# Mamba block and expert block on one token tile per core: the MLP input product in f32r, folded squares, one transpose of the own tokens, and another order of work and loads

### What does this kernel compute?

```python
x = L0_attn_x                                   # 4 x 256 x 256
xn = layernorm(x)
# s: Mamba-2 with residual, then a gated MLP with residual
h = mamba2(rmsnorm(xn, ln1_w), ...)             # z, x, B, C, dt projections; conv of 4 taps; scan; gate; rmsnorm; out_proj
x1 = xn + h
hh = rmsnorm(x1, ln2_w) @ mlp_in_w.T            # 256 -> 2 x 1024
s = x1 + (silu(hh[..., :1024]) * hh[..., 1024:]) @ mlp_out_w.T
# g: 8 routed experts (top 2 by sigmoid score, scaled by 2.5) and one shared expert
g = silu(moe(xn, gate_w, exp_wg, exp_wu, exp_wd, shared_wg, shared_wu, shared_wd))
return x + s * g
```

### Which lines change?

- The MLP input product is computed in f32r: ScalarE makes a high part of each quarter of mi (over the expert weights, which are done with), VectorE the low part (over mi itself) and both parts of x1; TensorE does three products of 512 columns in place of one.
- The squares of g are folded from 512 to 128 columns on VectorE ahead of the sum on TensorE, for the two of four blocks that reach it: two products in place of eight.
- Only xr is transposed. Its own half is also stored without the ln1 scale (xrawT) and feeds the experts and the router; the ratio of the two norms is applied later as one factor per token. The router's eight columns are in the dt product of the own tokens. xn is computed later, for the residual alone.
- ScalarE scales the last four tiles of wo too; GpSimd fills 128 columns of the dummy operand in place of VectorE's 512; 13 dummy products run ahead of the tokens, not 10.
- The x weights (chunk 4 ahead of 3), the expert weights of block 2 and both halves of z are issued ahead of the first broadcast of decays; wd is loaded in halves. The programs of all engines and the banks are put in another order: the x units come earlier, the down product of the experts starts ahead of the last quarter of the output projection.

```diff
-WARM = (10, 2)
+WARM = (13, 2)
...
-          ("wgate", KH * NE))
+          ("wdg", KH * (HEADS + NE)))
...
-        xnT = xr[:, PRE, :].rearrange("p (k t) -> p k t", k=KH)
+
+        xrawT = xr[:, PRE, :].rearrange("p (k t) -> p k t", k=KH)
...
-        x1T = xrT[:, :, 0:P]
+
+
+        x1T = sb("x1T", [P, 2, KH, P], F32R)
+        mi_hi = [sb_over(wgu_at + 2 * b * GUB * 4, f"mi_hi{b}", [P, MIB], F32R) for b in range(MBLK)]
+        mi_lo = [sb_over(mi_at + b * MIB * 4, f"mi_lo{b}", [P, MIB], F32R) for b in range(MBLK)]
...
             load_wx(1)
             load_c()
             load_wx(2)
+            load_wx(4)
             load_wx(3)
+            load_gu(2)
+            load_wz(0)
             load_gu(0)
-            load_wz(0)
-            load_wx(4)
             load_wz(1)
             load_decays(0)
             load_gu(1)
-            load_gu(2)
+            load_carried()
             load_decays(1)
-            load_carried()
+            load_gu(4)
             load_gu(3)
-            load_gu(4)
             load_wo(0)
             load_wo(1)
-            load_wd()
+            load_wd(0)
+            load_wd(1)
             load_mi(0)
             load_mi(1)
             load_mo()
...
-                        ins = dve.tensor_tensor(dst, pb[:, cols], sg[:, b % 2, cols], ALU.mult)
+                        ins = dve.scalar_tensor_tensor(dst, pb[:, cols], factor[:, 0:1], sg[:, b % 2, cols], ALU.mult, ALU.mult)
...
-                made(dve.memset(warm[:], 1.0), "warm_ready")
...
-                reached(dve, "rstd_ready", 2)
-                made(dve.tensor_scalar(xn[:], x_sb[:, OWN, :], mean_var[:, OWN, 0:1], rstd3[:, 2:3], ALU.subtract, ALU.mult), "normed")
 
             def place_xr():
                 pb = await_full(dve, ("xr", 1))
                 dve.wait_ge(loaded_a, 16)
-                is_free(dve.tensor_scalar(xrT[:, 1, :], pb[:, 0:SEQ], small["ln1"][:, 1:2], None, ALU.mult), ("xr", 1))
+                made(dve.tensor_scalar(xrT[:, 1, :], pb[:, 0:SEQ], small["ln1"][:, 1:2], None, ALU.mult), "xrT_placed1")
+                is_free(dve.tensor_copy(xrawT[:, 1, :], pb[:, P:SEQ]), ("xr", 1))
+
+            def factors():
+                reached(dve, "rstd_ready", 2)
+                made(dve.scalar_tensor_tensor(factor[:, 0:1], rstd3[:, 2:3], var3[:, 1:2], rstd3[:, 1:2], ALU.mult, ALU.mult), "factor_step")
+                reached(dve, "factor_step")
+                made(dve.tensor_scalar(factor[:, 1:2], factor[:, 0:1], -1.0, None, ALU.mult), "factor_step")
+                made(dve.tensor_scalar(factor[:, 2:3], factor[:, 0:1], ROUTED_SCALE, None, ALU.mult), "factor_step")
+
+            def normalise_xn():
+                reached(dve, "rstd_ready", 2)
+                made(dve.tensor_scalar(xn[:], x_sb[:, OWN, :], mean_var[:, OWN, 0:1], rstd3[:, 2:3], ALU.subtract, ALU.mult), "xn_ready")
...
-                made(dve.tensor_scalar(comb[:], wsc[:], wnorm[:, 0:1], ROUTED_SCALE, ALU.mult, ALU.mult), "comb_ready")
-
-            def scale_last_out():
-                dve.wait_ge(loaded_wo[1], 16)
-                dve.wait_ge(loaded_c, 16)
-                for j in range(CT - 4, CT):
-                    ins = dve.tensor_scalar(wo_sb[:, j, :], wo_sb[:, j, :], small["mnorm"][:, j:j + 1], None, ALU.mult)
-                made(ins, "last_wo_scaled")
+                reached(dve, "factor_step", 3)
+                made(dve.scalar_tensor_tensor(comb[:], wsc[:], wnorm[:, 0:1], factor[:, 2:3].to_broadcast([P, NE]), ALU.mult, ALU.mult), "comb_ready")
+
+            def fold_squares(q):
+
+                if q == 0:
+                    reached(dve, "gsq_summed", QUADS - 2)
+                else:
+                    reached(dve, "gsq_ready", QUADS)
+                for n, width in enumerate((2 * P, P)):
+                    if n > 0:
+                        reached(dve, f"gsq_folded{q}", n)
+                    made(dve.tensor_tensor(gsq[:, q, 0:width], gsq[:, q, 0:width], gsq[:, q, width:2 * width], ALU.add), f"gsq_folded{q}")
 
             def variance_g():
...
+            def low_mi(b, gu):
+                dve.wait_ge(high_mi[b], gu + 1)
+                cols = slice(gu * KH * 512, (gu + 1) * KH * 512)
+                dve.tensor_tensor(mi_lo[b][:, cols], mi_sb[:, b, cols], mi_hi[b][:, cols].bitcast(F32), ALU.subtract).then_inc(split_mi[b], 1)
+
             def place_x1():
                 pb = await_full(dve, ("x1t", 1))
-                is_free(dve.tensor_scalar(x1T[:, 1, :], pb[:, 0:P], small["ln2"][:, 1:2], None, ALU.mult), ("x1t", 1))
+                dve.wait_ge(loaded_c, 16)
+                made(dve.tensor_scalar(x1T[:, 0, 1, :], pb[:, 0:P], small["ln2"][:, 1:2], None, ALU.mult), "x1T_high1")
+                for k in range(KH):
+                    if k == 0:
+                        await_full(dve, ("x1t", 0))
+                    reached(dve, f"x1T_high{k}")
+                    pb = bank[FILLS[("x1t", k)][0]]
+                    ins = dve.scalar_tensor_tensor(x1T[:, 1, k, :], pb[:, 0:P], small["ln2"][:, k:k + 1], x1T[:, 0, k, :].bitcast(F32),
+                                                   ALU.mult, ALU.subtract)
+                    is_free(ins, ("x1t", k))
 
...
             gated(3)
-            scale_last_out()
+            fold_squares(0)
+            fold_squares(3)
             variance_g()
             residual()
             place_x1()
+            low_mi(0, 0)
+            low_mi(0, 1)
             variance_1()
+            low_mi(1, 0)
+            low_mi(1, 1)
             mlp_hidden(0)
             mlp_hidden(1)
             result(0)
...
-                is_free(act.activation(sg[:, b % 2, :], pb[:, 0:BLK], ACT.Silu), ("g", b))
+                reached(act, "factor_step")
+                is_free(act.activation(sg[:, b % 2, :], pb[:, 0:BLK], ACT.Silu, scale=factor[:, 0:1]), ("g", b))
...
+                act.wait_ge(loaded_a, 16)
+                for k in range(KH):
+                    ins = act.activation(wdg_sb[:, k, 0:HEADS], wdg_sb[:, k, 0:HEADS], ACT.Copy, scale=small["ln1"][:, k:k + 1])
+                made(ins, "wdg_ready")
 
             def place_xr():
                 pb = await_full(act, ("xr", 0))
                 act.wait_ge(loaded_a, 16)
-                is_free(act.activation(xrT[:, 0, :], pb[:, 0:SEQ], ACT.Copy, scale=small["ln1"][:, 0:1]), ("xr", 0))
+                made(act.activation(xrT[:, 0, :], pb[:, 0:SEQ], ACT.Copy, scale=small["ln1"][:, 0:1]), "xrT_placed0")
+                is_free(act.activation(xrawT[:, 0, :], pb[:, P:SEQ], ACT.Copy), ("xr", 0))
 
...
-            def place_xn():
-                pb = await_full(act, "xn")
-                ins = act.activation(xnT.rearrange("p k t -> p (k t)"), pb[:, 0:KH * P], ACT.Copy)
-                is_free(ins, "xn")
-
...
             def score_exp():
-                pb = await_full(act, "gate")
-                is_free(act.activation(score[:], pb[:, 0:NE], ACT.Exp, scale=-1.0), "gate")
+
+                reached(act, "v_ready")
+                reached(act, "factor_step", 2)
+                pb = await_full(act, "dt")
+                is_free(act.activation(score[:], pb[:, 2 * HEADS:2 * HEADS + NE], ACT.Exp, scale=factor[:, 1:2]), "dt")
...
-                is_free(act.activation(x1T[:, 0, :], pb[:, 0:P], ACT.Copy, scale=small["ln2"][:, 0:1]), ("x1t", 0))
+                act.wait_ge(loaded_c, 16)
+                made(act.activation(x1T[:, 0, 0, :], pb[:, 0:P], ACT.Copy, scale=small["ln2"][:, 0:1]), "x1T_high0")
+
+            def high_part_mi(b, gu):
+                act.wait_ge(loaded_mi[b], 16)
+
+                await_full(act, ("up", 2 * b))
+                await_full(act, ("up", 2 * b + 1))
+                cols = slice(gu * KH * 512, (gu + 1) * KH * 512)
+                act.activation(mi_hi[b][:, cols], mi_sb[:, b, cols], ACT.Copy).then_inc(high_mi[b], 1)
 
...
             begin()
             place_xr()
             high_xr()
-            place_xn()
+            score_exp()
             softplus_exp()
             softplus_log()
+            high_part_wx(2)
             first_tap(0)
-            high_part_wx(2)
+            high_part_wx(7)
             high_part_wx(3)
             first_tap(1)
             high_part_wx(4)
-            score_exp()
+            first_tap("bc")
             decays()
-            first_tap("bc")
             high_part_wx(5)
             first_tap(2)
+            high_part_wx(6)
+            first_tap(3)
...
             scale_out(0)
+            scale_out(1)
             square(1)
-            scale_out(1)
+            scale_out(2)
             square(2)
-            scale_out(2)
+            scale_out(3)
+            hidden_t(3)
+            hidden_t(2)
             square(3)
-            hidden_t(1)
-            hidden_t(2)
+            high_part_mi(0, 0)
             place_x1()
+            high_part_mi(0, 1)
+            high_part_mi(1, 0)
             square_x1()
-            hidden_t(3)
             silu_experts()
+            high_part_mi(1, 1)
```

(196 more changed lines are left out.)

67 lines of the change are left out of this document (34 added, 33 removed).

### What did one profiled run look like?

How to read it: one execution, slowest core, us unless ns; L and a number is a source line. 1 busy time by engine, 2 the same in 40 slices (tenths; PEclk the granted TensorE clock), 3 DMA queues, 4 the chain that set the end, 5 groups by cost and what they waited for, 6 DMA issues and landing times.

```text
span 88.5 us, 1549 instructions; the slowest of 8 cores (85.3 to 88.5 us)
## 1 busy us (share of the span) xinstructions
PE 83.2 (94%) x511; PEld 67.1 (76%) x511; DVE 53.6 (61%) x125; ACT 48.6 (55%) x115; POOL 41.6 (47%) x40
## 2 busy tenths in 40 slices
PE   3968999999999999999999999999999999999970
PEld 1316978898899989987689875998898887445960
DVE  2065070999999699999999996655912020030331
ACT  2313325949999999968915759878700041305210
POOL 0040500880096589456999999579602021400000
PEclk9999999999999999999999999999999999999999
DMA  0979999996079998999999999999997000000002
GB/s 15 298 142 246 298 324 377 313 294 251 19 222 254 276 233 293 300 207 225 185 364 430 348 308 312 318 343 321 359 333 307 4 0 11 0 0 0 0 0 59
DMA packets 4407, 19.01 MB, mean 215 GB/s; under 512 B 496, under 2 KB 1456, under 8 KB 3248
## 3 DMA queue, kind: packets, MB, share of 16 engines
q1 hardware_dynamic: 4016, 18.64, 69.5%
q10 hardware_dynamic: 384, 0.28, 1.0%
HBM read 18.75 MB, written 0.16 MB: 214 GB/s over the span
## 4 chain that ended last, share of the span: by engine, by line
PE 89%; DMA 4%; DVE 3%; POOL 1%; issue 1%; DVEq 0%
PE bank L1019 13%; PE bank L1009 8%; PE bank L1079 8%; PE bank L1119 8%; PE bank L1102 7%; PE bank L983 7%; PE bank L1057 4%; PE bank L1031 4%; PE bank L1047 4%; DMA x_sb<-in_x 4%; PE bank L975 4%; PE bank L1135 4%; PE bank L976 3%; PE bank L977 3%; PE bank L1067 2%; PE bank L1092 2%
## 5 line engine op out<-in xcount | busy, mean ns | idle before, releaser
L353 DVE SCALAR_TENSOR_TENSOR acc<-bank,pack_b,acc 128x255 f32<-128x255 f32 (+2 forms) x36 | 15.0, 473 | 3.1 <-ACT acc L647 2.3
L1019 PE MATMUL bank<-wgu_sb,xr 128*128 128x352 f32 x40 | 12.7, 459 | 0.0
L856 POOL TENSOR_TENSOR acc<-acc,last_tap 128x506 f32<-128x506 f32 x6 | 7.6, 1271 | 9.0 <-DVE acc L353 9.0
L865 POOL TENSOR_TENSOR wx_lo<-wx_sb,wx_hi 128x512 fp32r<-128x512 f32 x6 | 7.6, 1277 | 5.9 <-ACT wx_hi L721 5.9
L647 ACT ACTIVATE acc<-bank,pack_b 128x256 f32<-128x256 f32 x16 | 8.9, 571 | 2.2 <-PE bank L983 2.1
L871 POOL TENSOR_TENSOR m<-m,s_own 128x512 f32<-128x512 f32 x8 | 10.1, 1276 | 0.0
L1019 PEld LDWEIGHTS bank<-wgu_sb,xr 128*128 128x128 f32 x40 | 7.2, 190 | 3.2
L369 DVE TENSOR_TENSOR_SCAN m<-m,bank 128x512 f32<-128x512 f32 x8 | 9.4, 1204 | 0.0
L1009 PE MATMUL bank<-xrT,wz_sb 128*128 128x128 f32 x64 | 7.6, 275 | 0.0
L1009 PEld LDWEIGHTS bank<-xrT,wz_sb 128*128 128x128 f32 x64 | 7.4, 192 | 0.0
L975 PE MATMUL bank<-xrT_hi,wx_hi 128*128 128x256 f32 x24 | 7.4, 308 | 0.0
(11 more groups left out here) (130 smaller groups left out, 164.4 us busy)
## 6 DMA issues: line engine op xcount, KB each, us to landing
wgu_sb<-in_wgu SPq DMA_DIRECT2D x5, 704.0 KB, 11.2
wz_sb<-in_wz SPq DMA_DIRECT2D x2, 1024.0 KB, 14.0
m<-decay_rows SPq DMA_DIRECT2D x2, 1024.0 KB, 11.5
wo_sb<-in_wo SPq DMA_DIRECT2D x2, 1024.0 KB, 24.2
mi_sb<-in_mi SPq DMA_DIRECT2D x2, 1024.0 KB, 25.5
wd_sb<-in_wd SPq DMA_DIRECT2D x1, 1792.0 KB, 22.0
wx_sb<-in_wx SPq DMA_DIRECT2D x3, 512.0 KB, 10.0
cp<-decay_rows SPq DMA_DIRECT2D x2, 512.0 KB, 17.8
```

The source lines that it names most:

```text
L353: ins = dve.scalar_tensor_tensor(a, pb[:, jj * SEQ:jj * SEQ + SEQ - s], conv_w[:, tile, TAPS - 1 - s:TAPS - s], a, ALU.mult, ALU.add)
L1019: ins = pe.matmul(pb[:, 0:BLK], xnT[:, k, :], w[:, gu, k, :], start=(k == 0), stop=(k == KH - 1))
```

### What were the times without the change?

| what | value |
|---|---|
| time, median of 3 runs | 90.26 us (89.92 to 90.69) |
| the profiled execution: its own time, and the span of its slowest core (core 3) | 90.31 us, 88.5 us |
| spans of cores 0 to 7 | 87.5, 85.3, 85.5, 88.5, 88.0, 85.5, 86.3, 86.0 us |
| TensorE, weight loads of TensorE | 94%, 76% of the span |
| VectorE, ScalarE, GpSimd | 61%, 55%, 47% |
| chain of waits, by engine | PE 89%, DMA 4%, DVE 3%, POOL 1%, issue 1% |
| moved by DMA | 19.01 MB, mean 215 GB/s |

### Did it help?

Change in run time: -4.3%.

The changed kernel takes 85.93 us (85.34 to 86.14, 4 runs), 90.09 us before (89.00 to 90.69, 4 runs): ratio 0.957, 95% interval 0.946 to 0.967. The profiled execution took 86.02 us; its cores span 83.1 to 84.1 us, where those of before spanned 85.3 to 88.5 us. Times and ranges in this text are of all executions of a kernel, while the ratios, with their 95% intervals, leave out executions more than 1.5% above the fastest of the same kernel.

The account below looks back on a forecast made before the run. The prediction took TensorE to bound the kernel almost end to end. From 90.3 us it took 3.1 us of TensorE work and 0.5 us for the dummy products, and added 0.3 us of loss: 87.0 us, range 84.4 to 90.0.

Parts of the forecast that it names:

- 3.1 us less TensorE work: Tail and head: squares' sum 1.26 us, MLP input product 1.1 us, xn transposes 0.43 us and router product 0.34 us saved.
- the longer row of dummy products: Head: closing TensorE's pause ahead of the transposes gains core 3 1.6 us, but the slowest core only about 0.5 us.
- 0.3 us of loss: Middle and tail: VectorE waits may eat some head gain, and mi's low parts precede the MLP; 0.3 us in all.
- Folding the squares ahead of their sum: Tail: the squares' sum drops from eight products to two, a quarter of 1.68 us, so 1.26 us less.
- The MLP product in f32r: Tail: 24 f32r products at most 0.24 us each, 5.76 us against 6.87 us in f32, so 1.1 us less.
- The splits of the MLP weights stay hidden: Ahead of the MLP: mi's four low parts hide behind the rest of the down product; within 0.3 us total loss.
- strongest rival: Tail: low parts take 8.2 us, TensorE waits some 3 us; middle starves 2 us; 91.5 us. Slower by over 1%: 0.08.
- The rival's other half: Middle: the reordered programs starve on banks the convolution taps hold, another 2 us. Slower by over 1%: 0.08.
- The head's 0.77 us: Head: dropping the transposes of xn, 0.43 us, and the router's product, 0.34 us, was counted as gained time.
- TensorE time that is taken away counts: Whole kernel: TensorE savings shorten the time if other engines keep up; the chain stays on TensorE for 89%.

### Why was the prediction right, and where two of its terms were not?

The prediction said 87.0 us, from 3.1 us less TensorE work, 0.5 us from the longer row of dummy products and 0.3 us of loss. Measured were 85.9 us. The main cause is the one it named for the tail: TensorE is never idle there, and two pieces of its work shrank. From the first product of the output projection to the last of the MLP the median core gained 2.4 us, of 2.7 us in all, and the two pieces are 1.34 and 1.26 us shorter.

- **Folding the squares ahead of their sum, 1.26 us forecast: right.** Folding on VectorE cut the sum on TensorE from 1.68 to 0.34 us. With the eight products put back the kernel took 87.08 us, 1.15 us more.
- **The MLP product in f32r, 1.1 us forecast: right, a little small.** It took the estimate of at most 0.24 us for a product of 512 columns; the trace has 0.234 us, 5.61 us for all 24, in place of 6.87 us. With f32 put back the kernel took 87.6 us; by the ratios to before, 0.970 against 0.957, that is about 1.2 us, and the median core's span grew by 1.1 us.
- **The splits of the MLP weights stay hidden: right.** The four low parts are hidden behind the rest of the experts' down product and the first MLP products. The timeline of the changed kernel's core 0 shows VectorE and GpSimd at that place (start us, busy us):

```profile
69.16 2.35 DVE L565 TENSOR_TENSOR mi_lo<-mi_sb,mi_hi 128x1024 fp32r<-128x1024 f32 x2
71.49 2.40 DVE L565 TENSOR_TENSOR mi_lo<-mi_sb,mi_hi 128x1024 fp32r<-128x1024 f32 x2
71.66 1.45 POOL L965 TENSOR_TENSOR norms<-norms,power 128x1 f32<-128x1 f32 x1 [5.09 <-DVE norms L582]
```

  Four parts take 4.75 us. The prediction's strongest rival priced them at 8.2 us, from an operation of 512 columns that took 1.02 us beside GpSimd, and ended at 91.5 us (its own two losses, 3 and 2 us on top of 87.0, add up to 92.0). Here 1,024 columns took 1.2 us, the first two with GpSimd idle. GpSimd pays instead: its single-column power took 0.54 us at that place before, and takes 1.45 us beside the subtractions. The Trainium skill's page "SBUF — State Buffer", section "SBUF: two separate sides", says that a VectorE operation with two SBUF inputs and a GpSimd operation that reads SBUF hold their common port pair one after the other, each for a whole instruction. GpSimd's longer row agrees with it; VectorE's second pair took only 0.05 us more than its first, so a wait on its side does not show. TensorE has no idle time from 68 to 77 us:

```profile
68.00:71.00 3.00, 3.00 (x18) 2.66 (x15) 2.71 (x5) 2.65 (x5) 0.00 (x0) 1.00 0.02 5
71.00:74.00 3.00, 3.00 (x15) 2.43 (x14) 2.89 (x4) 2.02 (x3) 2.34 (x2) 1.00 0.01 3
74.00:77.00 3.00, 3.00 (x16) 2.36 (x15) 0.88 (x2) 0.96 (x2) 1.23 (x2) 1.00 0.00 0
```

  The rival's other half, a middle that starves on PSUM banks, didn't come either: on the slowest core the chain of waits stays on TensorE from 23.1 to 80.9 us without a break.

- **The head's 0.77 us: wrong, it brings almost nothing.** The step that failed is "TensorE time that is taken away counts", used for the head: the transposes of xn, 0.43 us, and the router's product, 0.34 us, were counted as gained, with only 0.3 us set aside for all losses. Without the two, the first product of x unit 2 (the third x projection, the first one in f32r) starts 0.4 us earlier on the median core (13.7 us, 14.1 us before), and the first product of the output projection 0.3 us earlier (56.55, 56.85 us), of which 0.22 us are transposes moved behind it. Between the two TensorE waits for weights whose low parts are made late, 0.3 to 1.1 us a core. Seven products, 0.84 us, added to the changed kernel in front of x unit 2 cost nothing: 85.64 us, and the last x unit is done as early as without them. The page of before showed TensorE at 9 in every slice there, but it was the page of core 3, whose slow first units had made TensorE the last to be ready. All seven other cores of before waited for ScalarE's silu at the transposes of x, 0.4 to 1.2 us; on core 7:

```profile
PE bank L1031 <- ACT xsT L662: 1.2, 1, 1.2
```

  The profile of the slowest core was read as that of all.
- **A longer row of dummy products, 0.5 us forecast: not borne out, and not excluded.** The forecast took core 3's slow first units, 6.03 us in place of 4.40, for the effect of TensorE's pause ahead of the transposes. But before, core 4 paused 1.5 us there, longer than core 3 with 1.0 us, and was not slow. With the ten dummy products of before put back into the changed kernel, the ratio to before is 0.956 (0.944 to 0.968), the same as with thirteen, and every core of its profile runs the x units at full speed. One of its four executions took 87.52 us all the same, with one core 2.4 us behind the median core. In 16 executions with thirteen dummy products (the changed kernel, and it with the f32 MLP product, with the full squares' sum, and with extra products at the head) no core was more than 1.75 us behind; the kernel with the old load order, whose cores lost 2 us and more to waits, is not among them. Whether the longer row prevents such a late core is open.
- **Not in the sum: the cores draw level.** The worst core was 1.7 us behind the median core before (median of 17 executions) and is 0.65 us behind after (4 executions); the median core itself gains 2.8 us (86.15 to 83.35 us). So of the slowest core's gain, 3.65 us by the medians of its spans (87.7 to 84.05 us), about 0.85 to 1.05 us are evenness. How one core fell behind is shown: before, core 4's first scan waited 3.0 us for the broadcast of decays, and TensorE then 1.7 us for VectorE. With three scans moved behind other work in the kernel before, both waits were gone there, but the median core became 1.1 us later and the time did not fall (ratio 1.004, 0.997 to 1.010). The worst core was then 0.7 us behind in five executions and 2.7 to 2.9 us in the five others. So what keeps the cores level after the change is open. It is not the dummy products alone: with ten of them the changed kernel had its worst core 0.3 to 0.45 us behind in three executions of four.
- **The load order is needed, not a gain of its own.** With the old issue order of the loads of z, of the expert weights and of the broadcasts under the new programs the kernel took 93.11 us, 7.2 us more: TensorE stood 2.2 to 6.1 us a core for expert weights. Whether the new load order alone would help the kernel before was not tried.

In all: 2.4 us of the median core's 2.7 us in the profiles come from the squares and the MLP product; the head gives 0.3 us at most; about 1 us more comes from the laggards. The forecast counted 0.77 us that is hardly there, with 0.3 us set against it, and put down 0.5 us to the longer dummy row where evenness brought some 0.85 to 1.05 us whose cause is open. These misses nearly cancel, which is luck. The squares and the MLP product gave a little more than forecast, and the rest lies within the spread of the runs (before: 89.00 to 90.69 us).

### What carries over to other kernels?

Work taken off the bottleneck engine pays where that engine is the last to be ready on every core; compare the waits of several cores before counting a saving, since the page of the slowest core can hide the wait that the others have. A cheap test of whether a stage is bound by an engine is to add as much of its work there as was saved, and see if anything moves. When a program's order and its load order are changed together, each has to be judged with the other in place. And cores that are level in one profile, or in half of the executions, are not yet level: the spans of all executions have to be looked at.

### What did the runs show of the hardware that was not expected?

A wait for one transfer cost more than its length. With the old order of loads under the new programs, TensorE stood on core 1 for 4.37 us, and then ran at the granted clock of 0.50 (1.2 GHz): eight products took 5.03 us, 2.50 us more than the 2.53 us at full clock, so that the wait cost 1.6 times its length. The added price did not follow the wait's length. On the eight cores the waits were 2.2 to 6.1 us and the same eight products took 4.0 to 5.0 us; on core 2, after the shortest, the clock read 0.57 from 33 to 37 us:

```profile
33.29 4.30 PE L1078 MATMUL bank<-wgu_sb,xr 128*128 128x352 f32 x8 [2.16 <-issue]
```

Over eight cores the executions with that wait had mean clocks of 0.962 to 0.981, and in one of them the one core at 1.000 spanned 84.3 us while others reached 91.9 us. The Trainium skill's page "TensorE: Matmul & The Clock Gate", section "HAM oscillation — how this bites in real kernels", describes the same: a wait for a transfer between groups of products, after which the next group starts at the half rate. These runs agree.

Pauses ahead of the first transposes gave no clear sign. A pause of 1.27 us (changed kernel, ten dummy products, core 0) and one of 1.5 us (before, core 4) left the products behind them at full speed; behind one of 1.0 us (before, core 3) they took up to twice their time, though the granted clock there reads 1.00.
